# Head stacks stored in final row order, division on GpSimd, and a softmax over four groups, in an attention and mixture-of-experts kernel

## The diff under test

The scratch tensors of q and k now hold three blocks for each head of a pair, in the row order of the stacks: the high part twice and the low part once. The part that the stack wants twice is stored twice. A store becomes six transfers of 64 rows, and a half group is read by eight transfers of 48 rows where it was twelve of 16 rows. To make rows of one head of a pair neighbours, the columns of the weights and biases of q and k are permuted ahead of the launch. The division of the outputs goes from VectorE to GpSimd, with four buffers in place of two. The gate's softmax keeps the logits of four groups, copied from PSUM by ScalarE, and runs once for all four. The semaphores' numbers follow.

```diff
         pT = r_.sb("pT", [P, 3, 2, HU, S], F16)
-        rinv = r_.sb("rinv", [P, 2, 8], F32)
-        osum = r_.sb("osum", [P, 2, 8, DH], F32)
+        rinv = r_.sb("rinv", [P, 4, 8], F32)
+        osum = r_.sb("osum", [P, 4, 8, DH], F32)
...
         xlnT = r_.sb("xlnT", [P, DC, T], F32)
-        lg = r_.sb("lg", [P, GB, E], F32)
-        lgx = r_.sb("lgx", [P, GB, E], F32)
-        lmax = r_.sb("lmax", [P, GB], F32)
-        lsum = r_.sb("lsum", [P, GB], F32)
+        lg = r_.sb("lg", [P, 16, E], F32)
+        lgx = r_.sb("lgx", [P, 16, E], F32)
+        lmax = r_.sb("lmax", [P, 16], F32)
+        lsum = r_.sb("lsum", [P, 16], F32)
...
         xln_v = xln_dram.rearrange("(g b) p d -> g p b d", b=GB)
-        heads_v = {"q": q_dram.rearrange("g x c (j e d) t -> g x e d (c j) t", e=2, d=DH),
-                   "k": k_dram.rearrange("g x c (j e d) t -> g x e d (c j) t", e=2, d=DH)}
...
+        write_v = {n: dram.rearrange("g c e n d j t -> g c n e (d j) t") for n, dram in (("q", q_dram), ("k", k_dram))}
+        read_v = {n: dram.rearrange("g c e n d j t -> g c e (n d) j t") for n, dram in (("q", q_dram), ("k", k_dram))}
...
-            sem = {"xnT": xnT_out, "k": k_split, "q": q_split, "oT": oT_out, "v": v32_ready, "wo": x2_ready, "lg": lgx_ready,
+            sem = {"xnT": xnT_out, "k": k_split, "q": q_split, "oT": oT_out, "v": v32_ready, "wo": x2_ready, "lg": lg_read,
...
             def spread_half(g, half):
-                sp.wait_ge(q_stored, 32 * (g + 1))
-                sp.wait_ge(k_stored, 32 * (g + 1))
+                sp.wait_ge(q_stored, 192 * (g + 1))
+                sp.wait_ge(k_stored, 192 * (g + 1))
...
                 t = slice(half * 2 * S, (half + 1) * 2 * S)
-                for e in range(2):
-                    for n in range(3):
-                        rows = slice(e * 64 + n * DH, e * 64 + (n + 1) * DH)
-                        sp.dma_start(raw(qs[half][rows]).rearrange("d c j t -> d (c j) t"), heads_v["q"][g % 2, STACK["q"][n], e][:, :, t]).then_inc(spread[half], 16)
-                        sp.dma_start(raw(kb[half][rows, :, :, e, :]).rearrange("d c j t -> d (c j) t"), heads_v["k"][g % 2, STACK["k"][n], e][:, :, t]
-                                     ).then_inc(spread[half], 16)
+                for ch in range(DC):
+                    for e in range(2):
+                        rows = slice(e * 64, e * 64 + 3 * DH)
+                        sp.dma_start(raw(qs[half][rows, ch]), read_v["q"][g % 2, ch, e][:, :, t]).then_inc(spread[half], 16)
+                        sp.dma_start(raw(kb[half][rows, ch, :, e, :]), read_v["k"][g % 2, ch, e][:, :, t]).then_inc(spread[half], 16)
...
                     sp.dma_start(x_res[:], x_v[r - 2]).then_inc(xres_loaded, 16)
-                for name, at, dram, tile, split, stored in (("k", 4, k_dram, kx, k_split, k_stored), ("q", 6, q_dram, qx, q_split, q_stored)):
+                for name, at, tile, split, stored in (("k", 4, kx, k_split, k_stored), ("q", 6, qx, q_split, q_stored)):
...
                             for half in range(2):
-                                sp.wait_ge(spread[half], 16 * 12 * (r - 1))
+                                sp.wait_ge(spread[half], 16 * 8 * (r - 1))
                         sp.wait_ge(split, r * 2 + i + 1)
-                        sp.dma_start(dram[r % 2, :, i].rearrange("x p t -> p x t"), raw(tile[:, i])).then_inc(stored, 16)
+                        for n, x in enumerate(STACK[name]):
+                            for e in range(2):
+                                sp.dma_start(write_v[name][r % 2, i, n, e], raw(tile[e * 64:(e + 1) * 64, i, x])).then_inc(stored, 16)
...
+            def divide(p):
+                g, b, half = p // 8, p % 8 // 2, p % 2
+                pool.wait_ge(o_read, p + 1)
+                pool.wait_ge(rinv_ready, p + 1)
+                if p % 8 == 0 and g:
+                    pool.wait_ge(oT_full, g * 2)
+                nc.gpsimd.tensor_tensor(on[:, b, half * P:(half + 1) * P].rearrange("p (h d) -> p h d", d=DH), osum[:, p % 4],
+                                        rinv[:, p % 4, :].unsqueeze(2).to_broadcast([P, 8, DH]), ALU.mult).then_inc(on_ready, 1)
...
             def step(r, s, n):
+                if n % 2 == 0 and 0 <= n - LO < NU:
+                    divide((n - LO) // 2)
...
                 if u % (U // 2) == 0:
-                    pe.wait_ge(spread[half], 16 * 12 * (g + 1))
+                    pe.wait_ge(spread[half], 16 * 8 * (g + 1))
...
                 if kind == "lg":
-                    act.wait_ge(lgx_ready, g + 1)
-                    nc.scalar.activation(lgx[:], lg[:], ACT.Exp).then_inc(lg_out, 1)
+                    act.wait_ge(lg_full, g + 1)
+                    if g % 4 == 0 and g:
+                        act.wait_ge(lgx_ready, g // 4)
+                    nc.scalar.activation(lg[:, g % 4 * GB:(g % 4 + 1) * GB, :].rearrange("p b e -> p (b e)"), ps[:, 0:GB * E],
+                                         ACT.Copy).then_inc(lg_read, 1)
...
                     exps(n)
+                if s == 14 and r - 3 in (3, 7, 11, 15):
+                    act.wait_ge(lgx_ready, (r + 1) // 4)
+                    nc.scalar.activation(lgx[:], lgx[:], ACT.Exp).then_inc(lg_out, 1)
...
-                g, b, half = p // 8, p % 8 // 2, p % 2
...
                 dve.wait_ge(pv_done, 2 * p + 2)
-                if p >= 2:
-                    dve.wait_ge(on_ready, p - 1)
-                nc.vector.reciprocal(rinv[:, half, :], o[:, :, 3 * DH:VP].rearrange("p h n -> p (h n)")).then_inc(rinv_ready, 1)
-                nc.vector.tensor_reduce(osum[:, half], o[:, :, 0:3 * DH].rearrange("p h (n d) -> p h d n", d=DH),
+                if p >= 4:
+                    dve.wait_ge(on_ready, p - 3)
+                nc.vector.reciprocal(rinv[:, p % 4, :], o[:, :, 3 * DH:VP].rearrange("p h n -> p (h n)")).then_inc(rinv_ready, 1)
+                nc.vector.tensor_reduce(osum[:, p % 4], o[:, :, 0:3 * DH].rearrange("p h (n d) -> p h d n", d=DH),
                                         AXX, ALU.add).then_inc(o_read, 1)
-                dve.wait_ge(rinv_ready, p + 1)
-                dve.wait_ge(o_read, p + 1)
-                if p % 8 == 0 and g:
-                    dve.wait_ge(oT_full, g * 2)
-                nc.vector.tensor_tensor(on[:, b, half * P:(half + 1) * P].rearrange("p (h d) -> p h d", d=DH), osum[:, half],
-                                        rinv[:, half, :].unsqueeze(2).to_broadcast([P, 8, DH]), ALU.mult).then_inc(on_ready, 1)
...
                         norm(x2, 1, norm_at[1, g], stats2_ready)
-                if kind == "lg":
-                    chain = Chain(dve, soft_link, g * 5)
-                    dve.wait_ge(lg_full, g + 1)
-                    l3 = ps[:, 0:GB * E].rearrange("p (b e) -> p b e", e=E)
-                    chain.link(nc.vector.tensor_reduce(lmax[:], l3, AXX, ALU.max))
-                    nc.vector.tensor_tensor(lg[:], l3, lmax[:].unsqueeze(2).to_broadcast([P, GB, E]),
-                                            ALU.subtract).then_inc(lgx_ready, 1)
...
-            def softmax_end(g):
-                chain = Chain(dve, soft_link, g * 5)
...
+            def softmax(q):
+                chain = Chain(dve, soft_link, q * 4)
+                dve.wait_ge(lg_read, q * 4 + 4)
+                chain.link(nc.vector.tensor_reduce(lmax[:], lg[:], AXX, ALU.max))
+                nc.vector.tensor_tensor(lgx[:], lg[:], lmax[:].unsqueeze(2).to_broadcast([P, 16, E]),
+                                        ALU.subtract).then_inc(lgx_ready, 1)
...
+            def softmax_end(q):
+                chain = Chain(dve, soft_link, q * 4)
                 chain.n = 1
-                dve.wait_ge(lg_out, g + 1)
+                dve.wait_ge(lg_out, q + 1)
...
                 chain.link(nc.vector.reciprocal(lmax[:], lsum[:]))
-                chain.link(nc.vector.tensor_tensor(lgx[:], lgx[:], lmax[:].unsqueeze(2).to_broadcast([P, GB, E]), ALU.mult))
-                chain.link(nc.vector.tensor_copy(c["aff"][:, g * GB * E:(g + 1) * GB * E], lgx[:].rearrange("p b e -> p (b e)")))
+                chain.link(nc.vector.tensor_tensor(c["aff"][:, q * P:(q + 1) * P].rearrange("p (b e) -> p b e", e=E), lgx[:],
+                                                   lmax[:].unsqueeze(2).to_broadcast([P, 16, E]), ALU.mult))
...
                     norm(x_in, 0, norm_at[0, r + 1], stats_ready)
-                if s == 15 and 0 <= r - 3 < G:
-                    softmax_end(r - 3)
+                if s == 14 and r - 3 in (3, 7, 11, 15):
+                    softmax((r - 3) // 4)
+                if s == 15 and r - 3 in (3, 7, 11, 15):
+                    softmax_end((r - 3) // 4)
...
     xln_dram = nc.dram_tensor("xln_scratch", [B, S, D], F32, kind="Internal").ap()
-    q_dram = nc.dram_tensor("q_scratch", [2, 2, DC, P, T], F32, kind="Internal").ap()
-    k_dram = nc.dram_tensor("k_scratch", [2, 2, DC, P, T], F32, kind="Internal").ap()
```

(15 more changed lines are left out.)

## The computation

```python
def attention(x, y, mask):                      # x is normalised first
    q, k, v = x @ Wq.T + bq, y @ Wk.T + bk, y @ Wv.T + bv     # 64 x 128 x (16 heads x 16)
    score = einsum('bqhd,bkhd->bhqk', q, k) / 4 + (1 - mask) * -1e9
    out = einsum('bhqk,bkhd->bqhd', softmax(score), v)
    return out.reshape(B, S, D) @ Wo.T + bo
def moe(x):                                     # x is normalised first, E = 8, k = 32
    affinity = softmax(x @ gate_w.T)            # over the 8 experts
    gating, idx = top_k(transpose(affinity), k) # the 32 best tokens of each batch and expert
    h = silu(x_in @ w_gate.T) * (x_in @ w_up.T) # x_in = x[idx]
    return zeros.at[idx].add(gating * (h @ w_down.T))
x = x + tanh(g_xattn) * attention(layernorm(x), ctx, mask)
x = x + tanh(g_ffn) * moe(layernorm(x))
```

## Baseline

| what | value |
|---|---|
| time, median of 3 | 2048.59 us (2046.27 to 2051.76) |
| profiled execution's own time | 2047.52 us |
| its span in the profile | 2045.8 us |
| TensorE (matmul) busy | 1808.4 us, 88% |
| VectorE busy | 1536.8 us, 75% |
| ScalarE busy | 1058.7 us, 52% |
| GpSimd busy | 582.9 us, 28% |
| mean granted TensorE clock | 0.931 |

### Its profile

The page is one execution under the profiler, slowest core; times in us unless marked ns, Lnnn a source line. Parts: engine busy times, 40 slices in busy tenths (PEclk is TensorE's granted clock), DMA queues, the critical chain, the costliest instruction groups (busy, mean ns, idle before and its releaser), DMA issues.

```text
span 2045.8 us, 36636 instructions
## 1 busy us (share of the span) xinstructions
PE 1808.4 (88%) x11912; PEld 1552.9 (76%) x11912; DVE 1536.8 (75%) x4747; ACT 1058.7 (52%) x2212; POOL 582.9 (28%) x647
## 2 busy tenths in 40 slices
PE   2588888988888885389999999999999999999994
PEld 1477676766676674378888888888888888888884
DVE  2699888898998885467776787776888766777654
ACT  1587777777777772434443445443444433444322
POOL 5344454555444533222120211211121110111000
PEclk9788989898889986689999999999999999999996
DMA  4999999999999972435353545535465443545315
GB/s 125 157 182 180 174 203 165 177 170 174 193 175 174 194 95 92 161 131 173 118 191 104 186 164 184 193 126 173 138 234 190 156 138 118 207 140 195 96 59 180
DMA packets 230124, 326.55 MB, mean 160 GB/s; under 512 B 17840, under 2 KB 182832, under 8 KB 227888
## 3 DMA queue, kind: packets, MB, share of 16 engines
q1 hardware_dynamic: 229936, 324.22, 64.7%
HBM read 231.88 MB, written 92.27 MB: 158 GB/s over the span
## 4 chain that ended last, share of the span: by engine, by line
PE 56%; DMA 1%; SPq 1%; POOL 1%; DVE 1%; ACT 0%; issue 0%; DVEq 0%; ACTq 0%
PE e_y L940 6%; PE e_y L939 6%; PE e_y L938 6%; PE e_g L921 6%; PE e_g L922 6%; PE e_g L923 6%; PE e_u L921 6%; PE e_u L923 6%; PE e_u L922 6%; PE e_beside L958 2%; PE e_beside L980 2%; POOL e_xlo L1113 1%; SPq L861 0%; PE e_beside L965 0%; DMA y<-e_cy 0%
## 5 line engine op out<-in xcount | busy, mean ns | idle before, releaser
L1086 ACT ACTIVATE e_hh<-e_g 128x512 f32<-128x512 f32 x256 | 153.1, 598 | 533.7 <-PE e_g L923 533.7
L501 ACT ACTIVATE a_prob<-a_negs,a_negmax 128x128 f32<-128x128 f32 x1024 | 326.2, 391 | 135.0 <-DVE a_negmax L573 133.2
L1263 DVE TENSOR_TENSOR e_hh<-e_u,e_hh 128x512 f32<-128x512 f32 x256 | 176.8, 691 | 288.3 <-PE e_u L923 287.5
L1107 POOL TENSOR_TENSOR e_xr<-e_xf,e_xr 128x256 fp32r<-128x256 f32 x128 | 108.8, 879 | 645.3 <-ACT e_xr L1009 645.3
L939 PE MATMUL e_y<-e_wlo,e_hhi 128*128 128x256 f32 x1024 | 289.7, 283 | 0.0
L940 PE MATMUL e_y<-e_whi,e_hlo 128*128 128x256 f32 x1024 | 289.5, 283 | 0.0
L938 PE MATMUL e_y<-e_whi,e_hhi 128*128 128x256 f32 x1024 | 288.5, 282 | 0.6 <-DVE e_hlo L1269 0.6
L1177 DVE TENSOR_TENSOR e_wlo<-e_stage,e_whi 128x1024 fp32r<-128x1024 f32 x192 | 242.9, 1266 | 3.6 <-ACT e_whi L1003 3.5
L401 PE MATMUL a_score<-a_kb,a_qs 128*128 128x256 f32 x512 | 163.7, 404 | 91.2 <-DVE a_negmax L573 64.5
L573 DVE CUSTOM_DVE_ANT_0 a_negs<-a_score,a_far 128x128 f32<-128x128 f32 x1024 | 234.1, 284 | 0.6 <-issue 0.5
L1003 ACT ACTIVATE e_whi<-e_stage 128x1024 fp32r<-128x1024 f32 x192 | 202.0, 1053 | 39.1 <-DMA e_stage<-wu 39.1
(11 more groups left out here) (140 smaller groups left out, 3829.0 us busy)
## 6 DMA issues: line engine op xcount, KB each, us to landing
e_stage<-wg SPq DMA_DIRECT2D x64, 512.0 KB, 6.2
e_stage<-wu SPq DMA_DIRECT2D x64, 512.0 KB, 5.2
e_stage<-wd SPq DMA_DIRECT2D x64, 512.0 KB, 5.4
a_qs<-q_scratch SPq DMA_DIRECT2D x192, 128.0 KB, 8.3
a_kb<-k_scratch SPq DMA_DIRECT2D x192, 128.0 KB, 8.9
k_scratch<-a_kx SPq DMA_DIRECT2D x32, 512.0 KB, 10.3
q_scratch<-a_qx SPq DMA_DIRECT2D x32, 512.0 KB, 6.8
rows_in<-e_gx SPq DMA_DIRECT2D x16, 1024.0 KB, 3.8
```

What stands on the lines that cost most here:

```text
L501: end = nc.scalar.activation(prob[:, u % 4, h, :], negs[:, u % 2, h, :], ACT.Exp, scale=-1.0, bias=negmax[:, u % 2, h:h + 1])
```

## Forecast, written ahead of the run

VectorE and TensorE were nearly full in attention; with VectorE relieved, TensorE would limit. Half the way from 46.2 to 42.1 us a group gains 2.1 us in each of 16 groups, 33 us: 2016 us, range 1985 to 2048.

## On the chip

New time over old: 0.984, so faster.

The kernel takes 2015.78 us (four runs, 2015.09 to 2017.43) against 2050.18 before: a ratio of 0.984, 95% interval 0.983 to 0.986, so 34 us less. The profiles are of executions of 2047.52 us before and 2017.43 us after, so they show 30 of these 34 us. All of it is gained in attention: from the first one-hot of the experts to the end of the span there are 1226.0 us before and 1226.6 after. From the first to the last of the 256 units, VectorE's first read of the scores goes from 61.7 to 777.7 us before and from 65.7 to 743.7 us after. That is 38.0 us less (44.9 to 42.5 us a group). The start is 4.0 us later, and the stretch from the last unit to the first one-hot of the experts is 3.4 us longer (42.1 to 45.4 us).

The account below looks back on a forecast made before the run.

Parts of the forecast that it names:

- VectorE limits: In attention: VectorE, busy 88.9 of 100 us, holds up the scores' matmuls by masking, about 4.2 us a group.
- TensorE's own work takes over as the limit: In attention after the change: VectorE needs some 37 us a group, TensorE 42.1 us, so TensorE becomes the limit.
- The sum for TensorE: Per attention group: 39.3 us of work plus waits of 1.4 us for normalised rows and 1.4 for stacks, 42.1 us.
- half of the way there taken: Per attention group: overlap is imperfect, so half the distance from 46.2 to 42.1 us is taken, giving 44.1 us.
- 1.4 us for the stacks: TensorE's wait for the stacks in each attention group, taken from waits of 11.8 and 2.1 us in 450.
- each of 16 groups gains 2.1 us: In attention: a group goes from 46.2 to 44.1 us, 33 us gained in all over 16 groups.
- the gate's softmax takes 0.8 us a group off the path: On VectorE: the gate's small steps, five a group at 0.19 us each, fall to a quarter, saving about 0.8 us.
- GpSimd has room for the division: In attention: GpSimd, busy 51.6 of 100 us, can take eight short divisions.
- the transfers are the danger: In attention: transfers are busy in nearly every slice, yet over long stretches move only 110 to 130 GB/s.
- the reads would be no slower: Stack reads: going to 48 partitions from neighbouring rows, they should at least match the old reads to 16 partitions.
- feared period of 48 us: Strongest way to a loss: reads stay at 115 GB/s, stores halve their rate; about 2080 us; slower overall had 0.14.
- GpSimd normalises about a unit (2.9 us) later: In attention: GpSimd waits for each output before it normalises, about 2.9 us later, called a smaller loss.

## Afterwards

### Why the prediction was right

The forecast was 2016 us, and the time is 2015.78 us. The main cause is the one forecast: VectorE limited attention and lost the division. With the new layout in both, moving the division to GpSimd took the kernel from 2041 to 2013 us, and the scores' wait for VectorE's masking from 38.1 to 6.2 us between 200 and 650 us. But this cause needed the other half of the change. With the division alone moved to GpSimd the kernel took 2061 us, slower than the 2049 before; with the new layout alone it took 2041; with both, and the softmax left as it was, 2013. The parts add up to 3 us of loss, together they gain 37 (both from differences of medians). Every run that moved the division also had its four buffers, so none separates the two.

That the number is met to less than 1 us is luck: several steps missed, in both directions.

- **That VectorE limits: right. That TensorE's own work takes over as the limit: only in part.** The scores hardly wait for VectorE after the change. But over ten whole groups in the middle of attention TensorE is busy the same 86% as before, and most of its idle time, 51 of 61 us, now goes to waits for GpSimd.
- **The sum for TensorE, 39.3 us of work and 2.8 of waits a group, and half of the way there taken: near by compensation.** Over ten groups the work is 37.2 us after the change (39.4 before), 2.1 less than the forecast held fixed. The slow v projections behind the waits for VectorE account for 1.4 us of the fall: 490 ns a matmul before, at a granted clock of 0.50 where a wait of 1.4 to 1.9 us had come first, and 389 ns after. The rest is spread over many instructions, and no run takes it apart. The waits went the other way, to 6.1 us a group: 4.3 for the normalised rows where the sum had 1.4, 0.9 for the divided outputs and 1.0 for VectorE, which it left out. Its 1.4 us for the stacks was misread, as 11.8 of the 13.9 us behind it are waits of the weight loads; the matmuls waited 2.1 us in 450 before, and not at all after. The group came to 43.3 us there, where 44.1 was forecast.
- **That each of 16 groups gains 2.1 us, 33 in all: near by a balance.** From the first unit to the last the profile shows 38.0 us gained, 2.4 a group, and 7.4 us given back at the two ends, which I hadn't counted: 4.0 at the start, where 24 short stores of 0.63 us go out ahead of the first read, and 3.4 at the end, where TensorE stood 3.8 us (0.9 before) for the normalised rows of the last group but one.
- **That the gate's softmax takes 0.8 us a group off the path: wrong.** With the division moved and the softmax left as it was, the kernel took 2012.6 us against 2015.8. Work taken from an engine that had stopped being the limit was worth nothing that these runs show.
- **That GpSimd has room for the division: true of its busy share, wrong of its order.** It was busy 51.6 of 100 us, and each division takes 0.40 us. But it takes its work in order, and had been waiting 270.7 us in all for the mask, harmlessly. With the division behind that wait and the old layout, TensorE waited 45.4 us in 450 for the divided outputs. Moving only the mask's place from slot 2 to slot 9 took this wait to zero and the time from 2061 to 2028 us. This is the larger part of why the layout mattered: with the division on GpSimd, the new layout lowered GpSimd's whole wait ahead of the mask from 192.5 to 137.2 us, and TensorE's wait for the outputs from 45.4 to 8.7 us in 450. The move of the mask gives 33 of the 48 us between 2061 and 2013. The other 15 go with waits for transfers that the old layout still had, for the stacks (15.2 us in 450) and, on GpSimd, for `x_res` (80.8 us); no run separates these.
- **That the transfers are the danger and the reads would be no slower: right in direction, too timid.** The reads rose from 109 to 123 GB/s to 165 to 176 GB/s where they run alone. I gave this no gain. With the division moved in both, the new layout turned 2061 us into 2013. The feared period of 48 us did not come. The Trainium skill, page "SBUF — State Buffer", section "Door 1: The DMA port swizzle", says that the rate depends on how many of 16 ports the partitions reach: partitions 0 to 15 reach four, about 109 GB/s, and 0 to 31 as well as 0 to 63 eight, about 218. The trace agrees with the first figure (109 to 123 GB/s); 48 rows come to 165 to 176 here and not to 218.
- **That GpSimd normalises about a unit (2.9 us) later, a smaller loss: right in size, but left out of the sum.** TensorE's wait for these rows went from 1.4 to 4.3 us a group. With GpSimd normalising first in the one slot where both fall together, the kernel took 1999.2 us, so 17 us of the gain had been lost there, about 4 of them at the end of attention.

### What to carry to other kernels

An engine's free time is no promise: before moving work to it, look at what it waits for in order, since a wait that cost nothing becomes the new work's delay. Where one part of a change frees an engine and another speeds the transfers, time each alone and both together; here neither part shows what the two are worth. Put work whose result is wanted soon ahead of waits for late transfers. Where several transfers of 16 rows feed one stack, store it so that one transfer of 48 can: here the reads then ran about 1.5 times as fast. And judge an engine's share over whole periods and by all of its waits together: over ten groups here one wait of TensorE fell by 36 us and the sum of its waits by 4.

### What the runs showed of the hardware

- A stall costs TensorE more than its length. In the kernel before, a wait of 1.7 us for VectorE at 302.4 us was followed by 5.7 us at a granted clock of 0.50 (the 1.2 GHz level), and eight matmuls of the v projection took 3.76 us that took 1.97 at 1.00. With the division alone moved, the granted clock was 1.00 (the 2.4 GHz level) up to 351.5 us; after 3.3 us of waiting for GpSimd it was 0.58, near the 1.2 GHz level, for the next 3 us. Four transposes took 0.60 us before the wait and 1.05 after.

```profile
340.00:351.50 11.50, 11.50 (x81) 7.63 (x80) 10.79 (x54) 10.68 (x29) 0.40 (x1) 1.00 1.16 142
351.50:355.00 3.50, 0.41 (x10) 0.28 (x8) 3.50 (x24) 2.02 (x6) 0.94 (x2) 1.00 1.12 287
355.00:358.00 3.00, 2.77 (x21) 2.74 (x22) 1.85 (x14) 1.88 (x6) 2.26 (x5) 0.58 1.05 403
358.00:361.00 3.00, 3.00 (x24) 2.83 (x24) 2.13 (x12) 2.78 (x7) 2.62 (x5) 0.85 0.47 180
```

- Eight transfers to 48 partitions move what twelve to 16 partitions did at about 1.5 times the rate, with pieces of 1 KB in both. That the number of ports reached is the cause fits in direction what the Trainium skill says (page "SBUF — State Buffer", section "Door 1: The DMA port swizzle"). No run varied the partitions alone: the number of transfers and the layout in DRAM changed with them.
- The division takes 0.40 us on GpSimd and took 0.29 us on VectorE as a median (0.43 on average, 0.93 at the longest, 200 to 650 us).
